# Reading the moving operand of a large product with a step of minus one

### What does this kernel compute?

```python
# x: (128, 128, 1024); subjects: (128,) in 0..7
w = weights[subjects]; b = bias[subjects]
y = einsum('bct,bcd->bdt', x, w) + b[:, :, None]      # (128, 128, 1024)
mean = y.mean(-1); var = ((y - mean) ** 2).mean(-1)
xn = (y - mean) * rsqrt(var + 1e-5) * ln_weight + ln_bias
out = einsum('bsk,ok->bso', xn, sign(weight))         # weight: (1024, 1024)
return x + out * max(abs(weight)) * gamma + beta
```

### Which lines change?

`signT` keeps its shape. Within each half of 512 columns the columns now lie in reversed order: the copy of block `j` writes its 128 columns backwards, to the mirrored place in its half. The large product reads each half with a step of minus one, so that the products land in the same columns of `big_ps` as before.

```diff
@@ product_step
                 return nc.tensor.matmul(big_ps[:, par, o:o + HALF], part[:, par, k * P:(k + 1) * P],
-                                        signT[:, k, o:o + HALF], start=(k == 0 and part is hi),
+                                        signT[:, k, o:o + HALF][:, ::-1], start=(k == 0 and part is hi),
                                         stop=(k == K - 1 and part is lo))
@@ keep
                 dve.wait_ge(turned, j + 1)
-                nc.vector.tensor_copy(signT[:, :, j * P:(j + 1) * P], turn_ps[j % 4])\
+                end = (j // 4 + 1) * HALF - (j % 4) * P
+                nc.vector.tensor_copy(signT[:, :, end - P:end][:, :, ::-1], turn_ps[j % 4])\
                   .then_inc(kept, 1)
```

### What did one profiled run look like?

How to read it: one execution, slowest core, us unless ns; L and a number is a source line. 1 busy time by engine, 2 the same in 40 slices (tenths; PEclk the granted TensorE clock), 3 DMA queues, 4 the chain that set the end, 5 groups by cost and what they waited for, 6 DMA issues and landing times.

```text
span 1212.3 us, 20908 instructions
## 1 busy us (share of the span) xinstructions
PE 1194.9 (99%) x6368; PEld 1025.6 (85%) x6369; DVE 997.3 (82%) x1311; ACT 902.2 (74%) x1802; POOL 186.6 (15%) x136
## 2 busy tenths in 40 slices
PE   6999999999999999999999999999999999999998
PEld 5888888888888888888888888888888888888887
DVE  7888888888888888888888888887888888888886
ACT  6677777777777777777777777777777777777773
POOL 0111111111111111111111111111111111111111
PEclk9999999999999999999999999999999999999999
DMA  7223322332332332233233223323323322332331
GB/s 278 70 105 112 130 104 104 132 110 104 120 122 104 108 134 104 104 127 115 104 117 125 104 104 134 108 104 123 119 104 113 129 104 104 132 110 104 121 122 69
DMA packets 41723, 140.65 MB, mean 116 GB/s; under 512 B 6385, under 2 KB 7410, under 8 KB 41714
## 3 DMA queue, kind: packets, MB, share of 16 engines
q1 hardware_dynamic: 39632, 140.53, 32.4%
q10 hardware_dynamic: 2082, 0.01, 0.1%
HBM read 73.41 MB, written 67.11 MB: 116 GB/s over the span
## 4 chain that ended last, share of the span: by engine, by line
PE 95%; DVE 2%; ACT 1%; issue 1%; DMA 1%; POOL 0%; SPq 0%; DVEq 0%; ACTq 0%
PE big_ps L308 76%; PE h_ps L278 18%; DMA w_rows<-in_L_ffn_weight 1%; DVE signT L433 0%; DVE h L387 0%; PE var_ps L288 0%; ACT hw L230 0%; DVE lo L403 0%; DVE sq_turn L409 0%; ACT hi L222 0%; DVE xs L395 0%; ACT w_sign L243 0%; DVE scaled L498 0%; DVE ys L376 0%; PE big_ps L330 0%
## 5 line engine op out<-in xcount | busy, mean ns | idle before, releaser
L308 PE MATMUL big_ps<-signT,hi 128*128 128x512 f32 x2064 | 651.8, 396 | 2.1 <-DVE signT L433 2.1
L308 PE MATMUL big_ps<-signT,lo 128*128 128x512 f32 x2064 | 638.9, 390 | 0.0
L308 PEld LDWEIGHTS big_ps<-signT,lo 128*128 128x128 f32 x2064 | 387.7, 188 | 84.1
L308 PEld LDWEIGHTS big_ps<-signT,hi 128*128 128x128 f32 x2064 | 378.3, 188 | 74.5 <-DVE signT L433 2.3
L230 ACT ACTIVATE hw<-h,lnw_t 128x128 f32<-128x128 f32 x1024 | 314.2, 390 | 135.6 <-DVE h L387 135.6
L572 POOL TENSOR_TENSOR rstd<-var_eps,neg_half 128x1 f32<-128x1 f32 x128 | 185.5, 1449 | 983.4 <-DVE var_own L425 976.6
L403 DVE TENSOR_TENSOR lo<-hw,hi 128x1024 fp32r<-128x1024 f32 x129 | 158.0, 1225 | 151.3 <-ACT hi L222 151.3
L278 PEld LDWEIGHTS h_ps<-subj_w,xc 128*128 128x128 f32 x2048 | 249.3, 192 | 9.9
L278 PE MATMUL h_ps<-subj_w,xc 128*128 x2048 | 249.9, 275 | 0.0
L207 ACT ACTIVATE x_copy<-xs 128x1024 f32<-128x1024 f32 x128 | 135.3, 1057 | 140.4 <-DMA xs<-in_x 140.4
L387 DVE TENSOR_TENSOR h<-h_ps,bias_dev 128x1024 f32<-128x1024 f32 x128 | 156.5, 1222 | 30.0 <-PE h_ps L278 30.0
(11 more groups left out here) (33 smaller groups left out, 136.3 us busy)
## 6 DMA issues: line engine op xcount, KB each, us to landing
xs<-in_x SPq DMA_DIRECT2D x128, 512.0 KB, 3.7
out<-ys SPq DMA_DIRECT2D x127, 512.0 KB, 2.9
w_rows<-in_L_ffn_weight SPq DMA_DIRECT2D x8, 512.0 KB, 8.0
subj_w<-in_L_cond_weights SPq DMA_DIRECT2D x1, 512.0 KB, 12.7
bias_dev<-in_fside_8xS SPq DMA_DIRECT2D x1, 512.0 KB, 13.5
out_gain<-in_L_ffn_gamma SPq DMA_DIRECT2D x1, 512.0 KB, 8.8
out_shift<-in_L_ffn_beta SPq DMA_DIRECT2D x1, 512.0 KB, 9.6
out<-ys SPq DMA_DIRECT2D x2, 256.0 KB, 2.0
```

Of the source, the lines that this page charges most:

```text
L308: return nc.tensor.matmul(big_ps[:, par, o:o + HALF], part[:, par, k * P:(k + 1) * P], signT[:, k, o:o + HALF], start=(k == 0 and part is hi),
```

### How fast was the old version?

| what | value |
|---|---|
| time, median of 2 runs | 1215.55 us (1215.12 to 1215.99) |
| time of the profiled execution | 1214.16 us |
| its span | 1212.3 us |
| mean granted TensorE clock | 0.999 of full speed |
| TensorE matmul busy | 1194.9 us, 99% of the span |
| VectorE busy | 997.3 us, 82% |
| ScalarE busy | 902.2 us, 74% |
| DMA | 140.65 MB, 116 GB/s |

### What was predicted before the run?

The prediction took TensorE, mostly the large product, to bound the kernel. It summed 1,215.55 us + 0 for the backward read + 0 for the sign-matrix copies to about 1,216 us, with a range of 1,209 to 1,238 us.

### What happened to the run time?

The kernel now needs 1.8% more time.

| | before | after |
|---|---|---|
| time, median of 2 runs | 1215.55 us (1215.12 to 1215.99) | 1237.12 us (1236.52 to 1237.73) |
| span of the profiled execution | 1212.3 us | 1234.7 us |
| mean granted TensorE clock | 0.999 | 0.999 |
| TensorE matmul busy | 1194.9 us | 1218.0 us |
| VectorE busy | 997.3 us | 999.9 us |

The changed kernel is slower: the ratio is 1.0177, with a 95% interval of 1.0134 to 1.0221, so that more than 2% is not excluded. That is 21.6 us. It lies inside the forecast range (1,209 to 1,238 us) by less than 1 us, and 21 us above the forecast time.

What follows compares the result with a forecast made beforehand.

Steps and rivals of the forecast that it cites:

- TensorE sets the time, by the distance between the matmuls of the large product: Whole span: 95% of the chain of waits on TensorE, 76% on the large product, 231 ns per matmul.
- The copies that fill the sign matrix cost the same backwards: Eight copies of 1,217 ns filling the sign matrix: expected 0 us added, at most 10 us if twice as long.
- A backward row has no gaps, so I expect the same pitch: Large product's moving operand: TensorE reads backwards as fast as forwards, steady window stays 9.19 us, term 0.
- The strongest other way, one column in five lost or half speed: Large product's backward reads stream slower: 238 us or 950 us added; most of the 0.29 chance of over 2% slower.

### Why was the prediction right and where it was wrong?

The forecast was 1,216 us, within 2% of before, with a range up to 1,238 us; 1237.12 us was measured, 1.8% slower. The median lies inside the range and within 2%, both narrowly (the interval of the ratio reaches 1.0221), and the time forecast, no change, did not come. Nothing in the forecast's reasoning gives a loss of this size, so that the range held was luck.

- **TensorE sets the time, by the distance between the matmuls of the large product.** Right. The span grew by 22.4 us, and the 128 windows account for 22.2 us of that: each holds 32 matmuls of the large product, which took 7.38 us before and 7.56 us after, while the projection and the small sum stayed at 1.81 us.
- **The copies that fill the sign matrix cost the same backwards.** Right. They took 1,215 ns each after 1,217, and with the reversed store kept and only the read turned forwards again the kernel took 1215.64 us, as before.
- **"A backward row has no gaps, so I expect the same pitch"** (the same distance between matmuls). This is the step that failed; its term was 0 and measured 21.6 us. A row without gaps does not settle the distance, for forward reads no more than for backward ones: in bursts of 64 such matmuls, added at the kernel's end with all other engines idle, 512 gapless fp32r columns took anything from 226.7 to 239.8 ns per matmul, by direction, start element and place of the weights.
- **The strongest other way, one column in five lost or half speed (1,453 us and more).** Its mechanism, that the read runs ahead only in rising order, would be a price per column. Backward minus forward was 6.4 ns at 512 columns, 4.1 at 448, 4.4 at 384, 0.3 at 320 and -1.2 at 256, so there is no such price. The forecast considered a large penalty and none, and nothing between.

The main cause of the measured outcome: with the backward read the 4,128 large matmuls start 233.3 ns apart, where with the forward read from the first element of a row they start 226.9 ns apart (both measured in bursts of 64). 4,128 x 6.4 ns are 26 us; 22 were seen, because the first two matmuls of each window take no longer than before, and in the next eight the kernel before is already 3 ns above its best distance (230 against 226.8 ns).

Direction is not special in kind. The kernel before, reading forwards, with its sign matrix placed 4 bytes later took 1249.93 us, 13 us longer than the changed kernel. The changed kernel with its matrix 12 bytes later took 1273.68 us. The layout before happens to be at the fastest distance measured (226.9 ns; the least of all bursts of 512 columns was 226.7), so another way to read could only lose or stay level: of the 14 first elements tried with forward reads six give 226.7 to 227.5 ns and eight are slower, and no backward read of 512 columns came below 232.5 ns.

The Trainium skill, page "TensorE: Matmul & The Clock Gate", section "Back-to-back issue gap", gives N / 2.4 + 2.5 ns as the isolated gap of warm matmuls, by which 512 columns would take an estimated 215.8 ns, and about 131 ns per matmul for a sustained stream of weight loads and matmuls at 512 columns. Here, at a granted clock of 1.00 and with one weight load per matmul, no fp32r burst of 512 columns came below 226.7 ns. Both figures are too low for this stream, the first by 11 to 24 ns, and the measurement decides.

What stays open is what inside TensorE or SBUF makes the time. It is not another engine: in the backward burst VectorE, ScalarE and GpSimd had 0.00 us of work. It is not the length of the weight load: with 32 weight columns instead of 128 the forward read got slower, from 227.0 to 230.5 ns, and the backward one went only from 233.3 to 232.5, although a load took 110 ns in place of 188. Shifting the weights by one element moved the forward read from 227.0 to 232.2 ns and the backward one by 0.2. Alternating the direction from one matmul to the next took 234.5 ns, not the mean of 230.1, so the step from one matmul to the next plays a part. How the read of the moving operand and that of the weights fall together in SBUF is a possible cause, but not a shown one. The order of the halves is not the cause either: the last product of each kernel, which finishes one half before the other, has 227.0 ns before and 233.3 ns after. A stream of matmuls with no weight loads between them was not tried.

### What carries over to other kernels?

Where a stream of matmuls sets the time, the direction and the first element of the moving operand, and the place of the weights, were worth up to 7% of the distance between matmuls here (226.7 to 243 ns), though TensorE's waits and its granted clock stayed as they were. Read the distance between starts in the timeline, not busy shares, and after any change that moves a tile by a few bytes compare that distance again. When a forecast rests on "the same work in another order", give a loss of a few per cent a place of its own between nothing and half speed.

### What did the runs show of the hardware that was not expected?

- A moving fp32r operand with a step of 2 took 450.5 ns per matmul of 512 columns, against 226.9 ns with a step of 1, and about 466 ns with a step of -2. The Trainium skill, page "SBUF — State Buffer", section "Door 1: The DMA port swizzle", says that two or more hits in each 16-byte line are enough for full bandwidth and that up to four fp32 elements of stride are free; a step of 2 has two hits in each such line and took double, so the measurement decides here.
- The start element has no simple rule: forward from elements 0, 7, 64, 256, 511 and 512 of a row took 226.7 to 227.5 ns, from 3 and 16 228.9 ns, from 4 231.4 ns, from 2, 6 and 8 233.3 to 233.4 ns, and from 1 and 5 235.9 to 236.4 ns.
- A backward write by VectorE, in runs of 128 elements, cost nothing: 1,215 ns for a copy of 1,024 elements per partition from PSUM (bf16) to fp32r, against 1,217 forwards.
